# Patch embedding with its operands exchanged and its product turned back, the class token's row written by ScalarE, and a new order of all engines' units

### Which function is being tuned?

```python
# images: (32, 3, 224, 224), patches of 16x16, 196 of them, 128 features
patches = x.reshape(B, 3, 14, 16, 14, 16).transpose(0, 2, 4, 1, 3, 5).reshape(B, 196, 768)
tok = patches @ conv_w + conv_b
h = jnp.concatenate([cls_token, tok], axis=1) + pos_embed      # class token in front, 197 rows
for i in range(4):                                             # 4 layers, 8 heads of 16
    y = layernorm(h); q, k, v = y @ qkv_w + qkv_b
    h = h + softmax(q @ k.T * scale) @ v @ proj_w + proj_b
    h = h + gelu(layernorm(h) @ fc1_w + fc1_b) @ fc2_w + fc2_b
h = layernorm(h)
# then: text rows (a tree position code built from the tokens) joined to h,
# one joint attention + MLP layer, one layer of 8 experts with the top two chosen
```

### Which lines change?

The weights become the stationary operand (112 x 128) and the patches the moving one (112 x 98). The result has features on partitions; VectorE copies it to SBUF, two transposes turn it back into another part of the same bank, and the position add reads it there. The class token and its position go as a 99th row into the tiles of bias and positions; ScalarE copies partitions 96 to 98 of the sum to `h` ahead of the position adds. The loads of ScalarE's function tables (gelu, exponential) become units that can stand apart from `hidden`. The maxima that guard the softmax are still sent by the sync engine. The order of the units changes on every engine, over the whole program; the lists below show only their beginning.

```diff
-    pos = ph.sb("pos", [TP, 2, D])
-    conv_bias = ph.sb("conv_bias", [TP, D])
-    first = ph.sb("first", [1, 2, D])
-    cls = ph.sb("cls", [1, NB, D])
+    pos = ph.sb("pos", [CP, 2, D])
+    conv_bias = ph.sb("conv_bias", [CP, D])
+    patches = [ph.sb(f"patches{p}", [D, 2 * TP]) for p in range(2)]
...
     def store_cls():
         act.wait_ge(set_up, H_ZERO)
-        act.wait_ge(cls_ready, 1)
-        act.dma_start(C.h[TP:TP + 1, :, 0, :], cls[:, :, :]).then_inc(cls_out, 16)
+        act.wait_ge(pos_ready, 1)
+        act.activation(C.h[96:CP, :, 0:2, :], pos[96:CP, :, :].unsqueeze(1).broadcast_to([CP - 96, NB, 2, D]), ACT.Copy)\
+           .then_inc(cls_out, 1)
...
+    def patches_out(n):
+        dve.wait_ge(embedded, 2 * n + 2)
+        if n >= 2:
+            dve.wait_ge(patches_turned, n - 1)
+        dve.tensor_copy(patches[n % 2][:, :], patch_bank[:, 0:2 * TP]).then_inc(patches_copied, 1)
 
     def add_position(n):
         if n == 0:
             dve.wait_ge(set_up, H_ZERO)
-            dve.wait_ge(pos_ready, 1)
-        dve.wait_ge(embedded, 2 * n + 2)
-        dve.tensor_tensor(C.h[0:TP, n, 0:2, :], patch_bank[0:TP, 0:2 * D].rearrange("p (c d) -> p c d", c=2),
-                          pos[:, :, :], ALU.add).then_inc(added, 1)
+            dve.wait_ge(cls_out, 1)
+        dve.wait_ge(patches_turned, n + 1)
+        dve.tensor_tensor(C.h[0:TP, n, 0:2, :], patch_bank[0:TP, TURNED_AT:TURNED_AT + 2 * D].rearrange("p (c d) -> p c d", c=2),
+                          pos[0:TP, :, :], ALU.add).then_inc(added, 1)
...
         if c == 0 and n >= 1:
-            pe.wait_ge(added, n)
+            pe.wait_ge(patches_copied, n)
         pe.wait_ge(copied, 2 * n + c + 1)
         for x in range(HP):
-            mm = pe.matmul(patch_bank[0:TP, c * D:(c + 1) * D],
-                           img[n % BUFS][:, 7 * c:7 * c + 7, x:x + PT * (GRID - 1) + 1:PT], w[:, x, :],
+            mm = pe.matmul(patch_bank[:, c * TP:(c + 1) * TP], w[:, x, :],
+                           img[n % BUFS][:, 7 * c:7 * c + 7, x:x + PT * (GRID - 1) + 1:PT],
                            start=(x == 0), stop=(x == HP - 1))
         mm.then_inc(embedded, 1)
+
+    def turn_patches(n):
+        if n == 0:
+            pe.wait_ge(set_up, IDENT_READY)
+        else:
+            pe.wait_ge(added, n)
+        pe.wait_ge(patches_copied, n + 1)
+        for c in range(2):
+            mm = pe.transpose(patch_bank[0:TP, TURNED_AT + c * D:TURNED_AT + (c + 1) * D],
+                              patches[n % 2][:, c * TP:(c + 1) * TP], C.ident[:, :])
+        mm.then_inc(patches_turned, 1)
...
+    def gelu_table(i):
+        act.preload_act_table_set("gelu_and_others")
+
+    def exponential_table(i):
+        act.preload_act_table_set("natural_log_exp_and_others")
...
             def _(pe):
                 M.embed(0, 0)
+                M.spread_tokens()
+                M.embed(0, 1)
+                M.turn_patches(0)
                 M.turn_small()
-                M.embed(0, 1)
-                M.spread_tokens()
+                M.tree_round(0)
+                M.tree_round(1)
                 M.embed(1, 0)
+                M.embed(1, 1)
                 L.turn_first(0)
-                M.tree_round(0)
+                M.turn_patches(1)
                 L.project_in(0)
-                M.embed(1, 1)
-                M.tree_round(1)
+                pe.wait_ge(M.added, 2)
                 M.embed(2, 0)
...
             def _(act):
                 act.preload_act_table_set("natural_log_exp_and_others")
+                M.load_tokens()
+                M.load_positions()
                 M.load_small()
-                M.load_positions()
+                M.right_halves(0)
                 M.query_key_biases_by_side()
-                M.load_tokens()
-                M.right_halves(0)
                 M.store_cls()
```

More of the change, by code:

```diff
@@ L182, in load_positions @@
         position = A["L0_tok_pos_embed"][0]
[L183 to L186, removed]
+        act.dma_start(pos[0:TP, :, :], position[1:NT, :].rearrange("(c p) d -> p c d", c=2)).then_inc(pos_in, 16)
+        act.dma_start(conv_bias[0:TP, :], row(A["L0_tok_conv_b"], TP)).then_inc(pos_in, 16)
+        act.dma_start(conv_bias[TP:CP, :], A["L0_tok_cls_token"][0]).then_inc(pos_in, 16)
+        for c in range(2):
+            act.dma_start(pos[TP:CP, c, :], position[0:1, :]).then_inc(pos_in, 16)
     def right_halves(n):
@@ L1548, in _ @@
                 M.load_first_image(1)
-                M.load_image(1)
-                M.load_image(2)
+                for u in range(1, 4):
+                    M.load_image(u)
                 load_row_biases(sp, C, A)
-                M.load_image(3)
                 L.stack_high(0)
@@ L1770, in _ @@
                     L.maximum(1, u)
+                L.maximum(2, 0)
                 L.softmax_divided(0)
-                L.maximum(2, 0)
+                L.maximum(2, 1)
                 L.attention_residual(0)
-                L.maximum(2, 1)
                 L.maximum(2, 2)
                 L.second_norm(0)
+                L.maximum(2, 3)
                 L.low_parts(3)
-                L.maximum(2, 3)
+                L.maximum(2, 4)
                 L.values_with_bias(2)
-                for u in range(4, 8):
+                for u in range(5, 8):
                     L.maximum(2, u)
@@ L1785, in _ @@
                 L.first_norm(4)
+                L.softmax_divided(1)
                 L.maximum(3, 0)
-                L.softmax_divided(1)
+                L.attention_residual(1)
                 L.maximum(3, 1)
-                L.attention_residual(1)
                 L.maximum(3, 2)
-                L.maximum(3, 3)
                 L.second_norm(1)
-                L.maximum(3, 4)
                 L.low_parts(4)
-                for u in range(5, 8):
+                for u in range(3, 8):
                     L.maximum(3, u)
@@ L1863, in _ @@
                 L.first_norm(9)
+                L.maximum(8, 0)
                 L.softmax_divided(6)
-                L.maximum(8, 0)
-                L.attention_residual(6)
                 L.maximum(8, 1)
                 L.maximum(8, 2)
+                L.attention_residual(6)
+                L.maximum(8, 3)
+                L.maximum(8, 4)
                 L.second_norm(6)
+                L.maximum(8, 5)
                 L.low_parts(9)
-                for u in range(3, 7):
-                    L.maximum(8, u)
                 L.values_with_bias(8)
+                L.maximum(8, 6)
                 L.maximum(8, 7)
@@ L1882, in _ @@
                 L.attention_residual(7)
-                for u in range(3, 6):
-                    L.maximum(9, u)
-                L.second_norm(7)
-                L.maximum(9, 6)
-                L.values_with_bias(9)
-                L.maximum(9, 7)
-                L.low_parts(10)
+                L.maximum(9, 3)
+                L.maximum(9, 4)
+                L.second_norm(7)
+                L.low_parts(10)
+                for u in range(5, 8):
+                    L.maximum(9, u)
                 L.mlp_residual(7)
@@ L1901, in _ @@
+                L.maximum(10, 5)
                 L.values_with_bias(10)
-                for u in range(4, 8):
-                    L.maximum(10, u)
+                L.maximum(10, 6)
+                L.maximum(10, 7)
                 L.mlp_residual(8)
                 L.first_statistics(12)
+                L.softmax_divided(9)
                 L.first_norm(12)
-                L.softmax_divided(9)
+                L.attention_residual(9)
                 L.maximum(11, 0)
-                L.attention_residual(9)
@@ L1910, in _ @@
                 L.maximum(11, 1)
+                L.second_norm(9)
                 L.maximum(11, 2)
-                L.second_norm(9)
+                L.low_parts(12)
                 L.maximum(11, 3)
-                L.low_parts(12)
                 L.maximum(11, 4)
-                L.maximum(11, 5)
                 L.values_with_bias(11)
-                L.maximum(11, 6)
-                L.maximum(11, 7)
+                for u in range(5, 8):
+                    L.maximum(11, u)
                 L.mlp_residual(9)
@@ L1921, in _ @@
                 L.first_statistics(13)
+                L.first_norm(13)
                 L.softmax_divided(10)
-                L.first_norm(13)
+                L.maximum(12, 0)
                 L.attention_residual(10)
-                L.maximum(12, 0)
                 L.maximum(12, 1)
+                L.maximum(12, 2)
                 L.second_norm(10)
-                L.maximum(12, 2)
+                L.maximum(12, 3)
                 L.low_parts(13)
+                L.maximum(12, 4)
                 L.values_with_bias(12)
-                for u in range(3, 8):
-                    L.maximum(12, u)
+                L.maximum(12, 5)
@@ L1935, in _ @@
                 L.first_norm(14)
+                L.maximum(13, 0)
                 L.softmax_divided(11)
-                L.values_with_bias(13)
```

(150 more changed lines are left out.)

942 lines of the change are left out of this document (484 added, 458 removed).

### Where does the old version spend its time?

One profiled execution on the slowest core, in us unless ns is written; L12 is line 12 of the kernel. 1 busy time (PEld: TensorE's weight loads), 2 busy tenths in 40 slices (PEclk: granted clock), 3 DMA queues, 4 the chain that ended last, 5 costly groups with the idle time before them and its releaser, 6 DMA issues.

```text
span 365.5 us, 8071 instructions; the slowest of 8 cores (357.5 to 365.5 us)
## 1 busy us (share of the span) xinstructions
PE 326.0 (89%) x2879; PEld 265.9 (73%) x2879; DVE 265.8 (73%) x937; ACT 210.9 (58%) x431; POOL 111.3 (30%) x199
## 2 busy tenths in 40 slices
PE   0778998999899998989889879989899899999995
PEld 0768894876777676757767667776677799998994
DVE  6426646676887778858667766977866789999993
ACT  3114442677977987978568756766635245534431
POOL 8110110223252224552352241365665503110000
PEclk9976998699999999999889989999999999999999
DMA  6981732444515321121021112000000303041400
GB/s 123 144 125 49 209 105 73 123 112 97 177 36 149 76 64 41 34 69 47 24 69 62 35 42 70 1 4 2 1 2 1 126 0 126 2 140 17 125 16 17
DMA packets 31410, 24.98 MB, mean 68 GB/s; under 512 B 6138, under 2 KB 30051, under 8 KB 30857
## 3 DMA queue, kind: packets, MB, share of 16 engines
q1 hardware_dynamic: 30891, 24.28, 25.8%
q10 hardware_dynamic: 478, 0.17, 0.2%
HBM read 14.01 MB, written 0.60 MB: 40 GB/s over the span
## 4 chain that ended last, share of the span: by engine, by line
PE 42%; issue 17%; SPq 10%; POOL 9%; DMA 9%; DVE 8%; ACT 3%; POOLq 0%; DVEq 0%
PE bank L1459 7%; PE bank L1468 7%; SPq L528 6%; DMA kst<-att_parts 4%; PE bank L786 3%; PE bank L1219 3%; SPq L521 3%; DMA h<-emb_cls 3%; PE bank L803 3%; PE bank L824 3%; PE bank L774 2%; PE bank L350 2%; DVE att_xm L671 2%; DMA emb_img<-in_x_dram 2%; DVE att_negm L595 2%
## 5 line engine op out<-in xcount | busy, mean ns | idle before, releaser
L595 DVE TENSOR_REDUCE att_negm<-bank 99x2 f32<-99x394 f32 x128 | 68.8, 560 | 16.4 <-PE bank L786 15.7
L701 ACT ACTIVATE att_E<-bank 99x396 f32<-99x396 f32 (+1 forms) x128 | 59.0, 500 | 19.5 <-PE bank L774 17.1
L786 PE MATMUL bank<-kst,qst 112*99 112x396 f32 x128 | 50.1, 416 | 7.5 <-DMA kst<-att_parts 5.0
L774 PE MATMUL bank<-qst,kst 114*99 114x198 f32 (+1 forms) x256 | 49.7, 291 | 0.8 <-DMA qst<-att_gmax 0.3
L774 PEld LDWEIGHTS bank<-qst,kst 114*99 114x99 f32 (+1 forms) x256 | 37.4, 177 | 6.6 <-DMA qst<-att_gmax 1.9
L350 PE MATMUL bank<-emb_w,emb_img 112*98 112x128 f32 x128 | 25.7, 370 | 11.2 <-DMA emb_w<-in_L_tok_conv_w_dram 11.2
L786 PEld LDWEIGHTS bank<-kst,qst 112*99 112x99 f32 x128 | 21.4, 175 | 19.0 <-DMA kst<-att_parts 8.5
L350 PEld LDWEIGHTS bank<-emb_w,emb_img 112*98 112x98 f32 x128 | 24.3, 270 | 11.3 <-DMA emb_w<-in_L_tok_conv_w_dram 11.2
L552 POOL TENSOR_TENSOR att_ve<-att_mv,eps 99x2 f32<-99x2 f32 x16 | 3.4, 212 | 92.4 <-DVE att_mv L609 92.4
L803 PE MATMUL bank<-att_E,vblk 98*32 98x198 f32 (+1 forms) x512 | 28.6, 341 | 0.2
L803 PE MATMUL bank<-att_E,oblk 98*32 98x198 f32 (+1 forms) x512 | 28.5, 340 | 0.0
(11 more groups left out here) (218 smaller groups left out, 812.6 us busy)
## 6 DMA issues: line engine op xcount, KB each, us to landing
qst<-att_parts SPq DMA_DIRECT2D x48, 99.0 KB, 2.6
kst<-att_parts SPq DMA_DIRECT2D x96, 49.5 KB, 2.4
tail_spread<-weights_dram SPq DMA_DIRECT2D x4, 1096.0 KB, 5.8
emb_img<-in_x_dram SPq DMA_DIRECT2D x9, 196.0 KB, 8.0
tail_ew<-in_L_ffn_w_dram SPq DMA_DIRECT2D x1, 1024.0 KB
tail_ew<-in_L_ffn_w_dram SPq DMA_DIRECT2D x2, 512.0 KB
emb_img<-in_x_dram SPq DMA_DIRECT2D x6, 98.0 KB, 4.8
layers_w_qkv<-in_L_tok_qkv_w_dram SPq DMA_DIRECT2D x1, 576.0 KB
```

What stands on the lines that cost most here:

```text
L595: dve.tensor_reduce(negm[p][:, c_, g::PAIRS], src, AX.X, ALU.max, negate=True).then_inc(maxed, 1)
L701: act.activation(E[c_][0:nk, g, :, :], score_bank[u % 2][0:nk, 0:2 * NTP].rearrange("p (j t) -> p j t", j=2), ACT.Exp, scale=HD ** -0.5).t ...
L774: mm = pe.matmul(score_bank[u % 2][0:nk, j * NTP:(j + 1) * NTP], kst[q4][0:GUARD + 2, j, g, c_ * CP:c_ * CP + nk], qst[q4][0:GUARD + 2, g, :],
L786: pe.matmul(max_bank[u % 2][0:CP, 0:2 * NTP], qst[q4][0:GUARD, g, c_ * CP:(c_ + 1) * CP], kst[q4][0:GUARD, :, g, :], start=True, stop=True ...
```

### How long did it take before?

| what | value |
|---|---|
| time, median of 3 runs | 366.87 us |
| the profiled execution: its own time | 367.32 us |
| its span on the slowest core | 365.5 us (cores: 357.5 to 365.5) |
| TensorE products, busy | 326.0 us, 89% |
| TensorE weight loads, busy | 265.9 us, 73% |
| VectorE, busy | 265.8 us, 73% |
| ScalarE, busy | 210.9 us, 58% |
| GpSimd, busy | 111.3 us, 30% |
| convolution products (L350), 128 pieces | 25.7 us busy, 370 ns mean |

### Faster or slower?

Change in run time: +4.6%.

| | before | after |
|---|---|---|
| time, median | 366.34 us (4 runs, 363.44 to 367.12) | 383.26 us (4 runs, 379.12 to 384.42) |
| ratio | 1 | 1.0457, 95% interval 1.0358 to 1.0555 |
| the profiled execution: its time, span of its slowest core | 367.32, 365.5 us | 384.42, 382.6 us |
| spans of the cores | 357.5 to 365.5 us | 369.1 to 382.6 us |

What follows compares the result with a forecast made beforehand. TensorE was taken to bound the kernel, busy for 326.0 of 365.5 us. The sum was 366.9 - 2 (first norm) - 4 (convolution), with 0 for the order, giving 361 us; range 353 to 369.

Steps and rivals of the forecast that it cites:

- the class token's row: Start of the kernel: its transfer no longer delays the first normalisation; about 3.8 us earlier there, 2 us counted.
- a cheaper convolution: Convolution on TensorE: 6.4 us saved on 128 pieces, 1.4 us for turning back; of net 5 us, 4 counted.
- the order free of charge: Rest of the program, where only the order changes: taken as 0, give or take 4 us.
- The row's transfer: Before image 0's position add: a 10.54 us transfer landing at 24.31 us; its 4.2 us of waiting was to go.
- The first norm: First normalisation, at the start: ready about 3.8 us earlier, of which 2 us counted because TensorE works in order.
- Turning the patches: Ahead of the first norm: two turns taken as 0.34 us; turning back in all four times 0.34, 1.4 us.
- the copy of the small turns: Ahead of the first norm: moving the small turns behind the second half was to save 0.9 us.
- Weights without stride: Convolution products: strided weights taken as the cause of 173 ns a piece; 115 to 130 expected with patches moving.
- The comparison with a product of the same size without stride, 110 ns: Convolution: a product with as many columns on either side but unstrided weights took 0.44 us for 4 pieces.
- its rival: Convolution: moving columns pay for stride too, it keeps 22 us; some 4 us more, 371 us; slower by over 1%: 0.15.

### Why was the prediction wrong?

The forecast was 361 us, a gain of 2 us from the class token's row and of 4 us from a cheaper convolution, with the order free of charge. Measured: 383.26 us. Two causes, each shown by a run, add up to the 4.6%. **The exchange of the convolution's operands alone costs 2.6% (375.09 us), and TensorE comes to its full clock some 20 us later with it. The new order of the units behind about 228 us, the joint stage above all, costs 2.0%: with that part put back in the old order, the kernel falls from a ratio of 1.0457 to 1.0255**, which is what the exchange alone gives (1.0261).

This split holds when the changes are added in this order. Taken the other way it looks different: with the old convolution put back into the new order, the kernel still takes 380.9 us (1.0402), which is not told apart from 1.0457. With it the attention maxima of the first step are turned 5.8 us late on TensorE (52.6 us against 46.8), and in the kernel with both changes the losses overlap (9.3 us at this mark, the first maxima, not 13).

- The row's transfer was to leave the path. Right, but it gave less than forecast. The first norm was to be 3.8 us earlier; it is ready at 25.6 us on the slowest core, where it had been 26.8. Turning the patches took 0.64 us at 1.2 GHz, not 0.34, and in VectorE's list the copy of the small turns still stands ahead of the position add, which starts at 22.68 us in place of 19.67. Even this bought nothing. TensorE works in its list's order and turned that norm only behind both halves of image 1, at 31.94 us, where it had been at 26.85. The forecast saw this placement and still counted 2 us.
- Weights without stride were to bring a piece from 173 to 115 to 130 ns, which gave the 4 us of the sum. This step failed first. A piece takes 171 ns at 2.4 GHz with the patches moving (170 to 173 before), and 222 ns at 1.2 GHz (221 before). The stride went along with the patches to the other side of the product. In kernels whose products were widened, a piece with 126 strided columns moving took 214 ns at full clock and one with 196 took 332 to 342 ns: 1.7 ns a column. The comparison with a product of the same size without stride, 110 ns, showed that the stride costs; it could not show that only the weight side pays. The forecast had this as its rival, but priced it at 371 us, without the clock. The Trainium skill, "SBUF — State Buffer", in its note on cachelines under "Door 1: The DMA port swizzle", says that an access to a new 16-byte line pays a penalty, so float32 can stride by four for free. By that note either operand pays at a stride of 16 elements, and the runs agree.
- Left out altogether: TensorE's clock. Most of this stage ran at 1.2 GHz before too, as the granted 0.64 of 20 to 30 us said, while the 173, 110 and 0.34 of the forecast are all from rows at 2.4 GHz. In the kernel before, the clock came up for good at 32 to 34 us on seven cores of eight, on six of them within a run of the convolution's products. With the exchange alone it came up at 51 to 58 us: by 60 us a core had 8 us at full clock in place of 27.6, and the first maxima were 7 us late; from there to the end nothing was made good. With order and exchange together the clock came up at 45 to 65 us.
- The order was to cost 0, give or take 4 us. This missed as well, and the size was outside the bound. Between the layers' end and the first quarter of the experts' first layer, the kernel before takes 45.9 us on every core, the kernel after 50.2 us, and 55.7 on cores whose clock fell to 1.2 GHz for 10 us close behind a wait of 1.80 us on VectorE. At full clock 2.0 us of the loss are waits of TensorE, the rest is ten more pieces between these marks. With the old order back it is 45.9 again. Ahead of that mark the new order wins 3 us (the lag shrinks from 9.3 us to 6.2), and the joint stage takes more than that.

The Trainium skill, "TensorE: Matmul & The Clock Gate", section "What's actually happening", says that the slow state is the default and that activity releases it. The traces agree with that much: these kernels start at 1.2 GHz and rise within dense products. The falls are less clear. In the four kernels measured with the new order of the joint stage 18 cores fell for 10 us close behind a wait of 1.80 us near 280 us, but 14 cores had this wait and no such fall, and in all kernels eleven falls of 10 us or more that began between 60 and 73 us had no wait over 0.9 us in the 15 us ahead.

What stays open. That the clock comes up late is shown to come with the exchange; how much of its 7 us at the first maxima the clock costs, and how much the turns, the copies and their holes, is not separated. Two cores give an idea. One core of the kernel before came up at 44.7 us only, 11 to 13 us behind the others, and had its first maxima at 49.4 us, 2.7 us late. And with the exchange alone, its products widened to 126 columns, one core was at full clock from 37.3 us on and had them at 47.8 us, 1 us late. Nor is it settled why the clock comes up late, whether from 98 columns in place of 128 or from the turns and what stands beside them. With 126 columns it rose at 25 to 33 us on six of eight cores but fell again, and the time was the same (ratio 1.0255 against 1.0261). No run removed the turns and kept the exchange. Which placements cost the new order its 5.8 us at the start is open too; in the new order with the old convolution, moving image 1's copy and the first turn forward won 0.8 us there and 2.7 us by the layers' end, and the time was not told apart.

### What carries over to other kernels?

When a product has a strided operand, exchanging the operands does not remove the stride: look for a product of the same strided columns on the moving side before counting a gain. In a stage that starts the program, ask first at which clock its rows were taken and what brings the clock up; a change there can cost more than its instructions if the clock comes up later with it. A reordered list is a change of its own, to be priced stage by stage between landmarks, even where the functions in that stage are untouched.

### What was not expected of the hardware?

- A piece with 98 or with 126 strided columns moving takes the same 222 to 225 ns at 1.2 GHz, but 167 to 171 and 214 ns at 2.4 GHz; with 196 columns it takes 332 to 342 ns at both. So 1.7 ns a strided column is a floor that the clock did not move in these runs; the faster clock took only a quarter off the convolution (222 to 171 ns), while it halved products without stride (1.67 to 0.83 us).
- With one list of units and full clock a stretch repeats to 0.1 us on eight cores (45.9 us on every core of four kernels); the cores differ by when their clock changes. Of the eight cores with 126 columns the one that rose for good at 37.3 us ended 5.5 to 10.5 us ahead of the others.
- Between those marks the same wait of 1.80 us was followed by 10 us at 1.2 GHz on 18 of 32 cores and left the clock up on the rest. Before the clock rose at 33.7 us TensorE was busy for 8.04 of 10 us; with the exchange it was busy for 8.57 of the same 10 us and the clock stayed down.
